# Second cross attention of an eight-layer stack: turning the second half of the maxima one step later, and issuing the third scores earlier

### What does this kernel compute?

```python
# x = x + tanh(g_xattn[2]) * attention(layernorm(x), ctx, mask_q, mask_k)
q = X @ Wq.T + bq                    # 32 heads of 16
k = ctx @ Wk.T + bk                  # 8 groups of 16, 4 heads share one
v = ctx @ Wv.T + bv
scores = einsum('bgrqd,bgkd->bgrqk', q, k) / sqrt(16)
scores = where(mask_q | mask_k, -inf, scores)
w = softmax(scores, axis=-1)         # over 256 keys
out = einsum('bgrqk,bgkd->bgrqd', w, v)
return out @ Wo.T + bo
```

### What was edited?

In the loop over `u` of TensorE the turn of the second half of the maxima goes from the head of `u == 0` to `u == 1`, behind `scores` and `scores_T` of `u == 0`. ScalarE's copy of it goes to `u == 1` as well. `scores` of `u == 2` is issued at the head of `u == 2`, ahead of `project_q` (where `t_ == 0`), `turn_o` and `scores_T`; for the other `u` it stays where it was. VectorE's list is as it was.

```diff
# TensorE
                         for u in range(G2):
+                            if more and u == 2:
+                                scores(i, st + 1, u)
                             if u == 0:
                                 if t_ == 0:
                                     pe.wait_ge(sig("front_bank_free"), fcount(i, par + 1, 4, TT, 2))
                                 elif not final:
                                     q_turned(i, st + 1, 1)
+                            if u == 1:
                                 pe.wait_ge(sig("mx4_ready"), nth(i, st, 2, 1))
                                 turn_max(i, st, 1)
                             if prev and u == 1:
...
-                            if more:
+                            if more and not (u == 2):
                                 scores(i, st + 1, u)
                             scores_T(i, st, u)
# ScalarE
                         for u in range(G2):
-                            if u == 0:
+                            if u == 1:
                                 max_out(i, st, 1)
```

### What does the profiler show before the change?

How to read it: one execution, slowest core, us unless ns; L and a number is a source line. 1 busy time by engine, 2 the same in 40 slices (tenths; PEclk the granted TensorE clock), 3 DMA queues, 4 the chain that set the end, 5 groups by cost and what they waited for, 6 DMA issues and landing times.

```text
span 3494.9 us, 50524 instructions
## 1 busy us (share of the span) xinstructions
PE 2962.4 (85%) x18610; PEld 1726.1 (49%) x18610; DVE 2604.6 (75%) x4642; ACT 1632.4 (47%) x2565; POOL 898.9 (26%) x1309
## 2 busy tenths in 40 slices
PE   4898798895588888568878866999999999988998
PEld 2343376664244444256656633445455454444665
DVE  5799859999776666588988878777777777765333
ACT  3000044444345555229877884444454454455433
POOL 2454200000310000015666676222222222211000
PEclk7999899998799999889999987999999999999999
DMA  7222122122211010300000021000000000011000
GB/s 264 77 81 81 40 61 61 55 67 72 56 25 32 17 31 10 115 16 2 1 1 1 1 87 61 7 7 7 1 7 7 1 7 7 1 58 43 13 18 18
DMA packets 52647, 132.55 MB, mean 38 GB/s; under 512 B 6417, under 2 KB 19537, under 8 KB 51153
## 3 DMA queue, kind: packets, MB, share of 16 engines
q1 hardware_dynamic: 43216, 96.11, 9.0%
q10 hardware_dynamic: 9216, 33.56, 3.1%
HBM read 119.03 MB, written 4.19 MB: 35 GB/s over the span
## 4 chain that ended last, share of the span: by engine, by line
PE 46%; DVE 30%; issue 13%; ACT 8%; POOL 2%; DMA 1%; DVEq 0%; SPq 0%; ACTq 0%; POOLq 0%
PE psum L1089 10%; PE psum L517 4%; PE psum L1977 4%; PE psum L2544 3%; PE psum L2503 3%; PE psum L668 3%; DVE area_g L464 2%; DVE area_c L2120 2%; PE psum L2513 2%; PE psum L2528 2%; PE psum L1991 2%; ACT area_g L2067 2%; PE psum L1316 2%; PE psum L1335 2%; DVE area_a L1678 2%
## 5 line engine op out<-in xcount | busy, mean ns | idle before, releaser
L2067 ACT ACTIVATE area_g<-area_a 128x2048 bf16<-128x2048 f32 x156 | 310.6, 1994 | 48.5 <-DVE area_a L2138 30.0
L1977 PE MATMUL psum<-area_c,ident_bf 128*128 128x128 bf16 x3584 | 245.6, 233 | 96.7 <-DVE area_c L2120 96.6
L172 POOL TENSOR_TENSOR rstd<-mean_var,eps_col 128x2 f32<-128x2 f32 x65 | 20.7, 319 | 1095.3 <-DVE mean_var L590 573.5
L517 PE MATMUL psum<-area_b,area_g 128*128 128x512 f32 x640 | 283.0, 602 | 19.6 <-DVE area_g L464 12.7
L1977 PEld LDWEIGHTS psum<-area_c,ident_bf 128*128 128x128 bf16 x3584 | 228.2, 105 | 125.7 <-DVE area_c L2120 119.1
L668 PE MATMUL psum<-xT_high,area_a 128*128 128x256 f16 x1024 | 238.3, 281 | 1.4 <-DVE xT_low L605 1.4
L668 PE MATMUL psum<-xT_low,area_a 128*128 128x256 f16 x1024 | 237.9, 281 | 0.0
L2503 PE MATMUL psum<-area_b,stage 128*128 128x512 f32 (+1 forms) x512 | 237.8, 547 | 0.0
L2794 DVE TENSOR_REDUCE small<-psum 128x1 f32<-128x384 f32 (+1 forms) x256 | 158.3, 619 | 71.8 <-PE psum L2504 70.9
L517 PEld LDWEIGHTS psum<-area_b,area_g 128*128 128x128 f32 x640 | 122.1, 193 | 179.8 <-issue 166.8
L2655 ACT ACTIVATE xn<-psum,small 128x384 f32<-128x384 f32 (+1 forms) x256 | 163.5, 639 | 96.1 <-DVE small L2794 95.9
(11 more groups left out here) (407 smaller groups left out, 7689.3 us busy)
## 6 DMA issues: line engine op xcount, KB each, us to landing
stage<-in_w ACTq DMA_DIRECT2D x24, 512.0 KB, 4.3
stage<-in_w SPq DMA_DIRECT2D x24, 512.0 KB, 3.6
area_g<-in_toeplitz SPq DMA_DIRECT2D x32, 256.0 KB, 3.4
area_b<-in_ctxT SPq DMA_DIRECT2D x15, 512.0 KB, 4.0
area_b<-area_b SPq DMA_DIRECT2D x24, 256.0 KB, 3.7
stage<-in_ctxT SPq DMA_DIRECT2D x9, 512.0 KB, 4.0
x_stream<-in_x SPq DMA_DIRECT2D x4, 1024.0 KB, 9.0
area_c<-in_ctxT SPq DMA_DIRECT2D x4, 1024.0 KB, 15.4
```

What stands on the lines that cost most here:

```text
L517: last = nc.tensor.matmul(psum[:, 4 * par + m, :], toep[:, par, (m - k) * P:(m - k + 1) * P], kv[:, par, k, :], start=(k == 0), stop=(k == m))
L1977: last = nc.tensor.matmul(psum[:, 1, t_ * P:(t_ + 1) * P], identb[:, :], above5[:, t_, c * P:(c + 1) * P], start=(c == 0), stop=(c == KE - 1))
L2067: nc.scalar.activation(junk5[t_], z5[b % 3][:, t_, :], ACT.Sign, bias=fine5[:, par, t_:t_ + 1], scale=-1.0, accum_out=signs5[:, t_:t_ + 1] ...
```

### How fast was the old version?

| | before |
|---|---|
| time, median of 3 | 3507.7 us (3496.23 to 3508.34) |
| profiled execution | 3496.68 us, span 3494.9 us |
| TensorE matmul busy | 2962.4 us (85%) |
| VectorE busy | 2604.6 us (75%) |
| ScalarE busy | 1632.4 us (47%) |
| chain that ended last | TensorE 46%, VectorE 30%, issue 13%, ScalarE 8% |
| first and last `turn_max` (line 1270) | 1002.2 us, 1410.7 us |
| `maxima` (line 1678) | x256, 163.7 us busy, 682 ns each |

### Did it help?

Run time stayed within half a per cent, down by 0.21%.

The kernel with the change takes 3494.24 us (median of 22 runs, 3488.87 to 3498.86) against 3500.8 us before (22 runs, 3492.85 to 3508.82). The ratio is 0.9979, with a 95% interval of 0.9971 to 0.9986: a small gain of 6.6 us. The 3507.7 us on which the forecast stands were the median of three runs; 22 runs of the same kernel give 3500.8. The profiled execution has a span of 3493.0 us.

What follows compares the result with a forecast made beforehand. TensorE and VectorE hand work to each other, neither full; TensorE sets the pace until the query projection. Minus 7.5 plus 8.5 is about plus 1 us of 3507.7; predicted 3507 us, range 3494 to 3517.

Steps and rivals of the forecast that it cites:

- The turn one group later: At each step's end, scores start before the last maxima end: some 0.5 us for each of 15 steps, minus 7.5 us.
- The third scores early: In 7 new-batch steps, query projection waits for second maxima: 1 to 1.4 us each, plus 7 to 10 us.
- later by as much: In steps with a new batch, the turn of the keys comes later by the projection's delay, 1 to 1.4 us.
- The rival that was named: Projection's delay absorbed later, VectorE gains step-end idle time: 1 to 1.2 us per step, 3490 us; 0.08 for over 0.5% faster.

### Why the prediction missed, and what made the kernel faster

**The main cause is TensorE's clock.** The change made the kernel 6.6 us faster (ratio 0.9979, 0.9971 to 0.9986). The forecast was 3507 us, about plus 1 us on 3507.7: a gain of 7.5 us and a cost of 8.5 us that cancel (added to 3507.7 they give 3508.7; the forecast says 3507). Some 7 us of the distance to the measured 3494.2 lie in the starting point, 3507.7 us from three runs where 22 runs give 3500.8; what is to be explained is a gain of 6.6 us where none was forecast.

The attention that was changed runs in 16 steps of 128 rows; "the stage" is the time from its first turn of the maxima to its last. Before the change TensorE stood idle for 1.1 to 1.45 us between two steps, ahead of the turn of the second half of the maxima, and in some steps the granted clock then fell from 2.4 to 1.2 GHz, so that the step took about 1.55 us more: 3 such steps in one trace, 4 in another. With the change there were none in two traces. A kernel in the old order shows it, with four matmuls of no use put into that idle time: no instruction of use moved, its ordinary steps kept their length (25.95 us, and 28.5 us where the projections of a new batch are in them), no step was lengthened, the stage went from 408.6 to 404.3 us, and the kernel was 8.4 us faster (0.9975, 0.9965 to 0.9985). The whole change has its stage at 404.5 and 404.7 us. That is 0.3 us longer than the old order with the idle time filled (0.5 us to the last output projection, 430.0 against 429.5 us). So in sum the new order brings nothing by itself: its first step is 3.0 us longer (21.0 against 18.0), and the rest of the stage is 2.7 us shorter.

**The step that failed: the sum took every duration at the clock of the rows.** Both of its terms were times of issue and of waiting, at full clock, and a term for the clock was missing: behind the idle time ahead of the turn the clock fell in some steps, which cost the stage 4.3 us on top of the waiting itself. The trace of before had it to see: a granted clock of 0.97 over the 16 steps, and steps of the same kind 25.95 and 27.5 us long. The two terms of the order do cancel, as forecast (4.5 us gained, 4.7 lost by the stages), but each was taken too large.

**The turn one group later: "0.5 us for each of 15 steps, minus 7.5 us".** The mechanism was right: the first half of the scores now runs before the last reduction ends. With this part alone, an ordinary step went from 25.95 to 25.35 us, one with a new batch from 28.5 to 28.1 us, and the kernel was 9.1 us faster (0.996 to 0.998). Against the old order with the idle time filled, the order gave 4.5 us of the stage (404.3 to 399.8) instead of 7.5. Behind the first step it gave 6.6 us, near the forecast; the first step took 2.2 us back (18.0 to 20.2 us). That was overlooked: in the very first step there are no values of a step before, so the key projection follows the turn at once and waits 1.2 us for ScalarE's copy of it, and the copy now stands behind an exponential. Part of the first step ran at a low clock in all kernels, but that isn't what makes it longer: at the same mean clock of 0.78 it took 18.1 us before and 20.2 us with the turn alone.

**The third scores early: "1 to 1.4 us each, plus 7 to 10 us".** Right in sign and a little too large: this part alone made a step with a new batch 0.9 us longer (28.5 to 29.4), left the others at 25.95 us, and made the kernel 7.1 us slower (1.001 to 1.0034). With the idle time filled in both it costs 6.5 us of the stage (404.3 to 410.8), and on top of the moved turn 4.7 us (399.8 to 404.5). With the whole change the query projection did slip by 1.54 us against the second maxima. What failed is the step from there: the turn of the keys was to come "later by as much". Counted from the same turn of the maxima, the projection's end came 1.14 us later, but with the scores out of the way the turn of the next inputs behind it came only 0.60 us later, VectorE's idle time ahead of the low half of the inputs shrank from 1.14 to 0.47 us, and the turn of the keys came 0.48 us later.

**The rival that was named** had the delay absorbed and VectorE gaining the whole idle time, at 3490 us. Absorption was a part of what happened (of the 1.14 us by which the projection ended later, 0.48 reached the turn of the keys), but steps with a new batch still became 0.4 us longer, so this is not why the kernel became faster.

**What stays open.** With the idle time filled the stage lost 4.3 us in the trace, and the medians 8.4 us (about 5 to 12 by the interval). The granted clock of whole runs points to the clock for the rest as well: it averaged 0.9440 in the nine runs with the fill and 0.9411 in the 19 runs of before beside them. An estimate from these: 0.0029 of 3490 us is some 10 us, if TensorE set the pace throughout. Runs of before spread over 16 us and those after the change over 10 us, so runs of before with more lengthened steps than in the two traces are likely, but where in the kernel they lost their clock wasn't measured. The kernel with the third scores early and the idle time filled was 4.7 us slower than before and 13.1 us slower than the filled one without them, with a stage only 6.5 us longer; in the two traces 6.9 us of the rest lie behind the stage, where the code is the same and the clock was 0.94 against 0.95. That isn't explained.

Which steps the clock falls in isn't explained either. In three traces of the old order 39 idle times of 1.09 to 1.45 us stood ahead of the turn, and 11 were followed by a fall. Idle times of 1.23 to 1.47 us also stand ahead of the keys' turn and the turn of the outputs, 14 in a trace. With the turn alone moved, and with the fill in the kernel before, all 28 of them were left, and only one, of 1.47 us in the first step, was followed by a fall.

The Trainium skill bears on this in "TensorE: Matmul & The Clock Gate", section "A second HAM failure mode: psum-queue depth-cycling": short idle times between groups of matmuls, while PSUM banks are passed around, made the clock go back and forth in a bf16 kernel with matmuls of 512 columns. This case's traces agree that short idle times between groups of matmuls can do so: idle times of 1.09 to 1.45 us stood ahead of the fall in 11 of the 13 lengthened steps.

### What carries over to other kernels?

When TensorE waits again and again at one place, read the granted clock and the lengths of like steps beside the wait: steps of the same kind that differ by 1.5 us show a loss that the length of the wait (1.1 to 1.45 us in every step) doesn't. To find out whether an order or the clock makes a difference, fill the idle time with matmuls of no use and change nothing else. A change of two parts is to be run as its parts: here the turn alone is 9.1 us faster and the third scores alone 7.1 us slower, and the whole is less than its better half.

### What did the runs show of the hardware that was not expected?

Right behind 11 of 39 idle times of TensorE of 1.09 to 1.45 us the granted clock fell from 2.4 to 1.2 GHz, and groups of matmuls of 0.61 us took 1.03 us. Split into idle times of 0.85 us and less with matmuls between them (the turn one group later, three traces), or filled but for some 0.2 us (the fill, two traces), the idle time was followed by no fall at that place, the edge of the loop with its idle time of some 3 us left out. Four matmuls of 512 columns for each of 16 steps, work that nobody uses, made the kernel 8.4 us faster.
